# VectorE's second-half list: score products ahead of value products, and a fourth value product buffer

### What is the reference?

```python
q = (x @ WQ_w + WQ_b).reshape(Bx, Lx, nh, d)
k = (x @ WK_w + WK_b).reshape(Bx, Lx, nh, d)
ak, av = ax @ WK_w + WK_b, ax @ WV_w + WV_b        # one row per sequence
K = concat([ak, k[l-1], k[l], k[l+1]])             # per token l
V = concat([av, k[l-1], k[l], k[l+1]])
alphas = softmax(einsum("blhd,blhjd->blhj", q, K) / sqrt(d))
att = einsum("blhj,blhjd->blhd", alphas, V).reshape(Bx, Lx, nh * d)
return x + att @ WO_w + WO_b
```

### What was edited?

The value products get a fourth buffer, which lies in the part of `x_raw` that held the second half's raw tokens. VectorE's list of the second half takes the second score product ahead of the first value product, the fourth ahead of the third and fourth value products, and later value products and low parts come one place later against the score products. In the output stage each value product comes ahead of the low part three chunks back, and VectorE's own sum comes ahead of a low part. ScalarE takes each high part one chunk later, behind the keys and weight roundings of that chunk. TensorE takes five instead of four output products of the first half between the softmax and the second half's output products, and the last two instead of three inside that loop.

```diff
-V_SLOTS = 3
+V_SLOTS = 4
-        value_term = sb("value_term", [P, V_SLOTS, TAPS, HALF])
+        value_terms_apart = sb("value_terms_apart", [P, V_SLOTS - 1, TAPS, HALF])
+
+        value_term = [value_terms_apart[:, n] for n in range(V_SLOTS - 1)]
+        value_term.append(x_raw[:, 1].rearrange("p k n -> p (k n)")[:, 0:TAPS * HALF].rearrange("p (j n) -> p j n", j=TAPS))
...
# TensorE
-            for c in range(1, NC - 3):
+            for c in range(1, NC - 2):
                 output_of(0, c, 1)
...
-            fill = {1: NC - 3, 3: NC - 2, 4: NC - 1}
+            fill = {1: NC - 2, 3: NC - 1}
...
# ScalarE, in the loop over c of the second half
                 keys_out(1, c)
                 for item in islice(ahead, 2):
                     weight_high(item)
-                if c >= 2:
-                    value_high(0, c - 2)
+                if c >= 3:
+                    value_high(0, c - 3)
+            value_high(0, 5)
             value_high(0, 6)
             exp_of(1)
...
# VectorE
             score_terms(1, 0)
+            score_terms(1, 1)
             value_terms(0, 0)
-            score_terms(1, 1)
+            score_terms(1, 2)
             value_terms(0, 1)
             value_low(0, 0)
-            score_terms(1, 2)
+            score_terms(1, 3)
             value_terms(0, 2)
+            value_low(0, 1)
             value_terms(0, 3)
-            value_low(0, 1)
-            for c in range(3, 7):
+            for c in range(4, 7):
                 score_terms(1, c)
-                value_terms(0, c + 1)
-                value_low(0, c - 1)
+                value_terms(0, c)
+                value_low(0, c - 2)
+            value_terms(0, 7)
+            value_low(0, 5)
             score_terms(1, 7)
             value_low(0, 6)
             logits_shifted(1)
...
             for c in range(3):
                 value_terms(1, c)
-            for c in range(3, NC):
+            value_low(1, 0)
+            value_terms(1, 3)
+            for c in range(4, NC):
+                value_terms(1, c)
                 value_low(1, c - 3)
-                value_terms(1, c)
+            own_value(1, NC - 1)
             value_low(1, NC - 3)
-            own_value(1, NC - 1)
             value_low(1, NC - 2)
             add_residual(0)
```

More of the change, by code:

```diff
@@ L545, in value_terms @@
                     dve.wait_ge(*value_summed(*HALVES[n - V_SLOTS]))
-                dve.scalar_tensor_tensor(value_term[:, n % V_SLOTS], window(c, h), key_to_value[:, c:c + 1], alpha,
+                dve.scalar_tensor_tensor(value_term[n % V_SLOTS], window(c, h), key_to_value[:, c:c + 1], alpha,
                                          ALU.add, ALU.mult).then_inc(value_term_ready, 1)
@@ L552, in own_value @@
                     dve.wait_ge(att_ready, SEQ[h, c] - VALS + 1)
-                dve.tensor_reduce(value[:, SEQ[h, c] % VALS, :], value_term[:, SEQ[h, c] % V_SLOTS].rearrange("p j n -> p n j"), AX.X,
+                dve.tensor_reduce(value[:, SEQ[h, c] % VALS, :], value_term[SEQ[h, c] % V_SLOTS].rearrange("p j n -> p n j"), AX.X,
                                   ALU.add).then_inc(own_value_ready, 1)
@@ L669, in pair_taps @@
                 pool.wait_ge(value_term_ready, SEQ[h, c] + 1)
-                own = value_term[:, SEQ[h, c] % V_SLOTS]
+                own = value_term[SEQ[h, c] % V_SLOTS]
                 pool.tensor_tensor(pair_value[:, n % PAIRS, :], own[:, 0, :], own[:, 1, :], ALU.add).then_inc(pair_ready, 1)
@@ L677, in add_value @@
                 pool.wait_ge(pair_ready, n + 1)
-                pool.tensor_tensor(value[:, seq % VALS, :], pair_value[:, n % PAIRS, :], value_term[:, seq % V_SLOTS, 2, :],
+                pool.tensor_tensor(value[:, seq % VALS, :], pair_value[:, n % PAIRS, :], value_term[seq % V_SLOTS][:, 2, :],
                                    ALU.add).then_inc(pool_value_ready, 1)
```

### What did one profiled run look like?

How to read it: one execution, slowest core, us unless ns; L and a number is a source line. 1 busy time by engine, 2 the same in 40 slices (tenths; PEclk the granted TensorE clock), 3 DMA queues, 4 the chain that set the end, 5 groups by cost and what they waited for, 6 DMA issues and landing times.

```text
span 93.4 us, 1659 instructions; the slowest of 8 cores (92.0 to 93.4 us)
## 1 busy us (share of the span) xinstructions
PE 86.5 (93%) x638; PEld 74.5 (80%) x638; DVE 60.6 (65%) x97; ACT 35.0 (37%) x83; POOL 53.0 (57%) x58
## 2 busy tenths in 40 slices
PE   5999999999999999999994799999999979999960
PEld 4756999996999996999992699998688846778830
DVE  1044144440429999799899955995766788688860
ACT  6244796568095400397452203313030022423200
POOL 0040499999937000079999999757400287987000
PEclk9999999999999999999999859999999999999999
DMA  2948999998999998987630000000049900000056
GB/s 14 300 126 243 321 297 288 202 252 195 270 322 304 267 225 200 189 268 155 189 128 6 0 0 7 0 0 0 0 64 206 178 1 11 0 0 0 32 197 220
DMA packets 7592, 13.25 MB, mean 142 GB/s; under 512 B 1056, under 2 KB 1312, under 8 KB 7584
## 3 DMA queue, kind: packets, MB, share of 16 engines
q1 hardware_dynamic: 7056, 12.10, 47.9%
q0 software_dynamic: 528, 1.05, 6.3%
HBM read 12.10 MB, written 1.05 MB: 141 GB/s over the span
## 4 chain that ended last, share of the span: by engine, by line
PE 66%; DVE 12%; POOL 7%; DMA 4%; issue 3%; ACT 3%; DVEq 1%; SPq 0%; POOLq 0%
PE ps_q L291 20%; PE ps_k L291 19%; PE ps_k L369 4%; POOL wo_lo L664 4%; PE ps_k L373 4%; DMA x_raw<-in_xT 4%; PE ps_k L370 4%; PE ps_o L346 4%; DVE raw L566 3%; DVE value_term L546 2%; PE ps_o L369 2%; DVE x_raw L537 2%; PE ps_o L373 2%; PE ps_o L370 2%; POOL value L678 2%
## 5 line engine op out<-in xcount | busy, mean ns | idle before, releaser
L546 DVE SCALAR_TENSOR_TENSOR value_term<-keys,key_to_value,ps_s 128x768 f32<-128x768 f32 x16 | 15.8, 1005 | 1.5 <-PE ps_s L359 1.5
L671 POOL TENSOR_TENSOR pair_value<-value_term 128x256 f32<-128x256 f32 x15 | 11.4, 760 | 9.5 <-DVE value_term L546 9.5
L664 POOL TENSOR_TENSOR wk_lo<-raw,wk_hi 128x512 fp32r<-128x512 f32 x8 | 10.4, 1296 | 10.4 <-ACT wk_hi L433 10.4
L664 POOL TENSOR_TENSOR wo_lo<-raw,wo_hi 128x512 fp32r<-128x512 f32 x8 | 10.2, 1291 | 10.6 <-ACT wo_hi L433 10.6
L678 POOL TENSOR_TENSOR value<-pair_value,value_term 128x256 f32<-128x256 f32 x15 | 11.6, 774 | 2.2 <-DVE wk_lo L558 0.5
L291 PE MATMUL ps_k<-x_lo,wk_hi 128*128 128x258 f32 (+1 forms) x64 | 11.4, 296 | 0.1
L537 DVE SCALAR_TENSOR_TENSOR score_terms_apart<-ps_q,biases,keys 128x768 f32<-128x768 f32 x8 | 8.1, 1011 | 5.0 <-PE ps_q L291 5.0
L291 PE MATMUL ps_k<-x_hi,wk_hi 128*128 128x258 f32 (+1 forms) x64 | 11.3, 296 | 0.0
L291 PE MATMUL ps_q<-x_hi,wq_hi 128*128 128x256 f32 x64 | 11.0, 291 | 0.0
L457 ACT ACTIVATE keys<-ps_k,neg_cond_key 128x257 f32<-128x257 f32 (+1 forms) x16 | 7.6, 473 | 9.0 <-PE ps_k L291 8.9
L291 PE MATMUL ps_q<-x_hi,wq_lo 128*128 128x256 f32 x64 | 10.9, 291 | 0.0
(11 more groups left out here) (72 smaller groups left out, 147.1 us busy)
## 6 DMA issues: line engine op xcount, KB each, us to landing
raw<-in_wk SPq DMA_DIRECT2D x8, 256.0 KB, 5.9
raw<-in_wq SPq DMA_DIRECT2D x8, 256.0 KB, 5.9
raw<-in_wv SPq DMA_DIRECT2D x8, 256.0 KB, 6.6
raw<-in_wo SPq DMA_DIRECT2D x8, 256.0 KB, 5.5
x_raw<-in_xT SPq DMA_DIRECT2D x4, 258.0 KB, 6.2
raw<-in_x SPq DMA_DIRECT2D x4, 256.0 KB, 3.6
raw<-in_bo POOLq DMA_DIRECT2D x1, 1024.0 KB, 10.2
out<-raw SPq DMA_DIRECT2D x3, 256.0 KB, 2.1
```

Source lines behind the costliest of these rows:

```text
L546: dve.scalar_tensor_tensor(value_term[:, n % V_SLOTS], window(c, h), key_to_value[:, c:c + 1], alpha, ALU.add, ALU.mult).then_inc(value_te ...
L664: pool.tensor_tensor(w_lo[w][:, c, :], raw_slot(item), w_hi[w][:, c, :].bitcast(F32), ALU.subtract).then_inc(w_low_pool, 1)
L671: pool.tensor_tensor(pair_value[:, n % PAIRS, :], own[:, 0, :], own[:, 1, :], ALU.add).then_inc(pair_ready, 1)
```

### How long did it take before?

| | before |
|---|---|
| time, median of 3 runs (us) | 96.27 (96.04 to 96.3) |
| the profiled execution's own time (us) | 95.17 |
| its span, slowest core (core 1) | 93.4 us, granted clock 0.982 |
| the other cores' spans | 92.0 to 92.9 us, granted clock 0.996 to 1.000 |
| core 2, among them | 92.4 us, granted clock 1.000 |
| TensorE busy | 86.5 us (93%) |
| VectorE busy | 60.6 us (65%) |
| GpSimd busy | 53.0 us (57%) |
| ScalarE busy | 35.0 us (37%) |

### Did it help?

Run time went down by 2.4%.

| | before | after |
|---|---|---|
| time, median (us) | 96.28 (4 runs, 96.04 to 97.91) | 93.88 (4 runs, 93.70 to 93.97) |
| ratio of times | | 0.976 (0.9724 to 0.9796) |
| profiled execution's own time (us) | 95.17 | 93.70 |
| span of its slowest core (us) | 93.4 | 91.9 (core 6) |
| lowest granted clock of a core in it | 0.982 | 0.999 |

One of the four runs before, that of 97.91 us, counts as slow (more than 1.5% above the fastest) and is left out of the ratio.

What follows compares the result with a forecast made beforehand. TensorE sets the second half's pace but is held by VectorE around 50 us; 1.7 us of waiting, 1.0 to 1.7 us of clock and some tenths were put at 3.0 us of 96.27, giving 93.3 us, range 92.3 to 95.2.

Steps and rivals of the forecast that it cites:

- the wait would go: Second half, before the queries of chunk 4: TensorE's idle time for the fourth score product goes, worth 1.7 us.
- the fourth score product would come just in time: Second half: VectorE waits for ScalarE's high part; the product ends near 50.0 us, as TensorE finishes three collections at 50.1.
- full 2.85 us: Two value products (1.92 us) and low part (0.93 us) ahead of the fourth score product; not all expected as gain.
- the clock drop would go with the wait: After TensorE's idle stretch near 50 us: the lower granted clock most likely goes too, worth 1.0 to 1.7 us.
- perhaps half of the drop: Share of the clock drop's 1.7 us of lost work said to reach the end on the slowest core.
- a new wait of 0.6 us would come ahead of the last score product: Second half: VectorE gains a low part before the last score product, so 0.6 us is allowed for a new wait.
- be paid back by the output order: Output stage: five filled products cover the softmax gap that left TensorE idle about 0.6 us, offsetting the new wait.
- the way to a slower kernel that the forecast named: Later high and low parts delay the last score product; TensorE idles before the output, the clock falls: 96.9 us; slower 0.07.
- The allowance: The 0.6 us set aside for a new wait before the last score product, where VectorE gains a low part.
- some tenths at the end: Last term of the sum, beside 1.7 us of waiting and 1.0 to 1.7 us of clock: a small further gain.
- the 0.6 us wait for the first high part: Softmax gap before the output products, TensorE idle about 0.6 us; five filled products were to cover it.

### Why was the forecast right, and too high by 0.6 us?

The forecast was a gain of 3.0 us, to 93.3 us, from terms that add up to 2.7 to 3.4 us and some tenths; the kernel took 93.88 us, a gain of 2.4 us. The main cause of the gain is one wait: TensorE idled 1.73 us at 50 us of the span for the fourth score product of the second half, which VectorE made behind two value products and a low part. With this product made earlier the wait is gone, and the part of the span between the two spreadings of softmax weights fell from 28.51 us (mean of the cores at the full clock) to 26.64 us.

- **That the wait would go (1.7 us): right.** With VectorE's new order up to the last score product alone, three buffers and all else as before, that part took 26.6 us and the kernel 93.11 us, against 96.10 us for the kernel before beside it. With VectorE's list left as it was, and TensorE collecting the fourth product three chunks later, it took 26.6 to 27.1 us and the kernel 93.27 us. So the wait was the cost, not the length of the list, and the fourth buffer wasn't needed for it.
- **That the fourth score product would come just in time, held back by ScalarE's later high part: right.** VectorE waited 1.39 us for that high part, and the product ended at 50.86 us, 0.4 us ahead of its collection at 51.30 us. The low part ahead of it took 0.55 us instead of the 0.93 us that had been allowed. The "full 2.85 us" of the forecast adds durations that overlap; by the starts (48.12 and 50.81 us) it was 2.69 us, which changes nothing, as the forecast didn't count on it.
- **That the clock drop would go with the wait, for 1.0 to 1.7 us: right.** Of 56 executions of a core before, 16 had a mean granted clock of 0.982, and the slowest core was among them in each of seven runs; in 128 executions of four kernels without the wait, one of them with VectorE's old list, none was under 0.992. This made the slowest core about 1.17 us longer, within the range of the sum, while "perhaps half of the drop", as the forecast also had it, would have been 0.85 us. In the profiled case the drop came right behind the idle time, with a mean of 0.63 over 4.6 us, so part of that stretch ran at 1.2 instead of 2.4 GHz. This agrees with the Trainium skill, "Trainium Architecture — The Big Picture", section "What this means for kernel authors", by which TensorE runs at 1.2 or 2.4 GHz depending on recent activity.
- **That a new wait of 0.6 us would come ahead of the last score product, and be paid back by the output order: wrong.** The collection of that product began with no such wait (64.68 us, behind matmuls that ended at 64.70 us), so the way to a slower kernel that the forecast named, TensorE idle there and the clock falling, didn't come about either. The allowance kept the forecast 0.6 us lower than its other terms would have made it, and so nearer to what was measured, by luck.
- **That the output stage would give "some tenths at the end": wrong, and this is the step that failed.** The forecast counted the 0.6 us wait for the first high part, which the fifth filled product does cover, and stopped there. It didn't follow VectorE's new order through that stage. There the second low part now comes behind two value products: its high part was ready at 75.97 us, it ran from 76.60 to 77.60 us, and TensorE waited 0.90 us for it. Besides starting later it took 1.00 us, beside a sum of GpSimd, where the second low part takes 0.48 us with VectorE's old order of this stage; by an estimate from these two, that is 0.52 us of the 0.90 us. From the second spreading to TensorE's end it took 18.59 us, against 18.09 us before. With only VectorE's old order of this stage put back, it took 17.63 us, with 0.01 us of idle time, and the kernel 92.54 us. So the new order there costs 0.96 us, and the rest of the change earns 0.46 us in that stage.

The sum as measured: 1.87 us of waiting and 1.17 us of clock, less 0.50 us in the output stage, is 2.5 us, against 2.40 us between the medians. The 0.1 us that is left is less than the scatter of the cores' starts: the first spreading comes anywhere from 42.1 to 43.4 us after. It stays open how much of the 0.46 us is the fill, the buffer or ScalarE's order.

### What carries over to other kernels?

When the engine that sets the pace idles for one item of another engine's fixed list, move that item ahead, or have it used later: both gave the whole wait back here, 1.9 and about 1.7 us. Follow a reordered list through every stage that it touches, since "products first" was right where a product was awaited and cost 0.96 us where a low part was. Look also at what an instruction newly runs beside: with the new order the low parts of the output stage took 0.76 us in the mean instead of 0.48 us. On eight cores, price an idle stretch of TensorE at more than its length if the granted clock falls behind it on some core, because the slowest core sets the time: 1.7 us of waiting cost 1.2 us more here.

### What did the runs show of the hardware?

In the profiled execution before, all eight cores had the same idle time of TensorE (1.72 to 1.75 us), and the granted clock fell behind it on core 1 alone. In seven more executions the mean clock that goes with the drop (0.982) came on 16 of 56 cores, on at least one in each; with the kernel after, which has a wait of 0.90 us instead, on none of 32. Why some cores drop and others don't stays open.

VectorE's low part (128x256 elements) takes 0.48 us at 67.04 us after, where GpSimd adds nothing, and 1.00 us at 76.60 us, where GpSimd's timeline has a sum that starts at the same moment:

```profile
76.60 0.72 POOL L687 TENSOR_TENSOR value<-pair_value,value_terms_apart 128x256 f32<-128x256 f32 x1 [0.47 <-POOL pair_value L680]
```

The Trainium skill, "SBUF — State Buffer", section "Who interferes with whom", says that a VectorE instruction with two inputs in SBUF contends with a GpSimd instruction that reads SBUF, and that the order of issue decides which of the two is held. The rows agree on the first, and don't show the second, as both start at 76.60 us: the low part reads two tensors of SBUF and took about twice as long, while the value products at 74.75 and 75.67 us, one input of which is in PSUM, took 1.01 us with GpSimd adding beside them.

The length of the low parts changed with the order of VectorE's list. The groups view has the eight low parts of the output stage (us in total, then mean ns) in the kernel after and, in the second line, with VectorE's old order of that stage put back:

```profile
L562 DVE SCALAR_TENSOR_TENSOR wk_lo<-value,cond_value_biased,wk_hi 128x256 fp32r<-128x256 f32 x8 | 6.1, 759 | 0.7 <-ACT wk_hi L470 0.7
L562 DVE SCALAR_TENSOR_TENSOR wk_lo<-value,cond_value_biased,wk_hi 128x256 fp32r<-128x256 f32 x8 | 3.9, 484 | 2.2 <-ACT wk_hi L470 2.2
```

No run here kept the order and took GpSimd's sums away, so that they are the cause is not shown by itself.
